# Smaller weighted sums, another buffer for the expert rows, a wait per gate tile and loops of two images in a hybrid attention kernel

## The chip, the cores and the metric

The kernel runs on one core of one Trainium2 chip. The core has five engines with instruction queues of their own: PE (TensorE, matrix products), DVE (VectorE), ACT (ScalarE), POOL (GpSimd) and SP (SyncE, which here only issues DMAs). They run side by side and meet by semaphores: an instruction counts a semaphore up when it is done, and another engine's queue waits for a count. The metric is the device time of one execution in microseconds (us), as the median of several runs. One execution of the kernel before was recorded by the hardware profiler.

## The reference

Sixteen images of 192 channels and 32 × 32 points go through three residual blocks. The first is small in time: a clustering of pooled points, once for all images. Then each point is a token (1024 a picture, 192 wide):

```python
x = x + conv_cluster(group_norm(x))                 # once, ahead of the loop
t = tokens(x)                                       # 16 x 1024 x 192
# attention, with t normalised
q, k, v, g = split(ln(t) @ W_qkvg + b_qkvg)
scores = softmax(q @ k.T * scale)                   # 1024 x 1024
gw = softmax(g @ W_gp); gw = gw @ gw.T              # gate rows, 1024 x 1024
scores = scores * keep_top_values(gw, k=204)        # the 204 largest of each row
t = t + (scores / (scores.sum(-1) + 1e-8) @ v) @ W_proj + b_proj
# mixture of four experts, two of them for each token
p = softmax(ln(t) @ gate_w + gate_b); top2 = top_k(p, 2)
t = t + sum(weight(e) * (gelu(ln(t) @ w1[e] + b1[e]) @ w2[e] + b2[e]) for e in top2)
return image(t)
```

## The kernel before

An image has eight tiles of 128 tokens. Work is pipelined over images. One turn of the loop holds the attention of image i, the first output transposes of image i-2, the tokens and gates of image i+1 (`tokens_and_gates`), and the expert products of image i-1, with the threshold search of image i+1 going on beside them. Each engine's program is written out by hand in its own order. PE, ACT, POOL and DVE each have a loop `Fori(2, LAST)` of 13 turns, one image a turn; SP has no loop, its instructions are unrolled.

**Attention.** For each tile PE makes scores (L659 to L663, five products of split f16 parts), ACT their exponentials (L1260), DVE masks them by the gate (L2047, with a running sum), PE transposes them (L894), ACT and DVE write them as two f16 parts (L1269, L2055), and PE multiplies with the values (L906 to L908). DVE scales the result (L2062 to L2064 prepare the divisor, L2067 applies it to `t`).

**Tokens and gates.** DVE takes variances (L1704, L1707), POOL the reciprocal root by a power (L1344), DVE normalises into `xn` (L1713), PE transposes `xn` into X1 and X2 by way of PSUM, and queries, values and gate rows follow. X1 holds the transposed tokens of the attention norm, X2 those of the norm ahead of the experts. Parts of X2 and `xn` are free at times and then hold other things.

**Experts.** The router's table says to which row of `xs_dram` (a buffer in HBM, two halves taken in turn) each token goes. SP turns X2 back into rows by four DMA transposes (`make_rows`, L430), POOL scatters these rows by indirect DMAs (`scatter`, L1372). SP then loads blocks of 256 rows, transposed, into four slots called `blocks_x` (`load_block`, L434); before, these slots lie in X2, so `move_blocks` waits for `rows_made` and `router_done` of the newer image. PE multiplies them by the expert's weights: up products L659 to L663 into PSUM, ACT adds the bias and applies gelu (L1214), splits (L1205), POOL takes the low part (L1349), down products L698 to L700. There are 11 blocks and 33 up steps an image. SP stores result rows to `ys_dram` (L439).

**Weighted sums.** When the results of image f are stored, POOL gathers each token's two rows with 16 indirect DMAs (L1391) into `y_first` (in the buffer `rows`) and `y_second` (in `h`), multiplies them by the router's weights (L1397) and adds them to the residual `y` (L1399), which SP has loaded (L422). Then POOL copies the next image's table (`keep_table`, L1353 and L1354), makes the bias terms of its blocks (`block_biases`, L1361 to L1367) and goes on to the reciprocal roots of `tokens_and_gates` (L1344).

**Search.** For each row of the gate matrix a threshold is sought that keeps 204 values. Four rounds are shared: DVE counts tiles 0 to 3 (`count`, L1945), ACT tiles 4 to 7 (L1197), and `next_round` waits for ACT's counts. A fifth round counts all tiles on DVE. Ahead of the first round DVE waits until all eight tiles of `gw` have been copied from PSUM by ACT. Where rows stay unsettled, an exact search runs (in two images of this input).

Of the kernel before, what the change touches and what calls it, by code (L numbers as in the profile page):

```python
# [6 lines left out]
F16 = mybir.dt.float16  # L7
# [106 lines left out]
def build(nc, x_in, consts, cW1, cb1, cW2, cb2, alpha, beta, Wqkvg, bqkvg, Wproj, bproj, Wgp,  # L114
# [9 lines left out]
    with ctx:  # L124
# [137 lines left out]
        def place(ap, at, n):  # L262
            return ap[:, at:at + n]
# [61 lines left out]
        y_first = place(rowsf, 0, TILES * CH).rearrange("p (n c) -> p n c", n=TILES)  # L325
        b1_terms = place(h32f, TILES * CH, BLOCKS * HT * EXPERTS).rearrange("p (b j e) -> p b j e", b=BLOCKS, j=HT)
        y_second = place(h32f, 0, TILES * CH).rearrange("p (n c) -> p n c", n=TILES)
        blocks_x, blocks_x1 = ([X[:, k, :].rearrange("p (r n) -> p r n", r=4) for k in range(4)] for X in (X2, X1))
        gw_first, gw_second = (place(gwf, at, TILES * CH).rearrange("p (n c) -> p n c", n=TILES) for at in (0, TILES * CH))
        b1_terms_last = place(gwf, 2 * TILES * CH, BLOCKS * HT * EXPERTS).rearrange("p (b j e) -> p b j e", b=BLOCKS, j=HT)  # L330
        triangle = cst[:, C_TRI:C_TRI + 64].bitcast(F16)
# [38 lines left out]
        def _(sp):  # L370
# [47 lines left out]
            def load_residual(f):  # L418
                sp.wait_ge(s.t2_saved, 16 * (f + 1))
                if f >= 1:  # L420
                    sp.wait_ge(s.ot_done, 4 * f)
                sp.dma_start(y[:, :, :].rearrange("p n c -> p (n c)"), res_dram[f % 2]).then_inc(s.residual_loaded, 16)  # L422

            def make_rows(f, parts=range(4)):
                if f >= 2:
                    sp.wait_ge(s.y_summed, f - 1)
                sp.wait_ge(s.x2t_hi, 4 * (f + 1))
                sp.wait_ge(s.x2t_lo, 4 * (f + 1))
                for r in parts:
                    sp.dma_start_transpose(rows[:, :, r * 128:(r + 1) * 128], X2[:, r, :]).then_inc(s.rows_made, 16)  # L430
# [8 lines left out]
                sp.dma_start(ys_dram[at:at + BLOCK, :].rearrange("(k p) c -> p k c", k=2),  # L439
                             y_rows[:, b % 2, :].rearrange("p (k c) -> p k c", k=2)).then_inc(y_stored[b % 2], 16)  # L440

            def move_blocks(f, newest):
                sp.wait_ge(s.scattered, 16 * PICKS * TILES * (f + 1))
                sp.wait_ge(s.rows_made, 16 * 4 * (newest + 1))
                sp.wait_ge(s.router_done, newest + 1)
                if f >= 1:
                    sp.wait_ge(s.f1_done, STEPS * f)
                for b in range(4):
                    load_block(f, b)
                for b in range(BLOCKS):  # L450
                    if b + 4 < BLOCKS:
                        sp.wait_ge(s.f1_done, STEPS * f + HT // 2 * (b + 1))
                        load_block(f, b + 4)
                    if b >= 1:
                        store_block(f, b - 1)
                store_block(f, BLOCKS - 1)
# [56 lines left out]
            for i in range(1, images):  # L513
                if i < LAST:
                    load_next(i + 1)
                if i >= 3:
                    store_image(i - 3, i - 2)
                keep_residual(i - 1)
                if i >= 2:
                    load_residual(i - 2)  # L520
                make_rows(i - 1)
                if i >= 2:
                    move_blocks(i - 2, i - 1)
# [5 lines left out]
        def _(pe):  # L529
# [410 lines left out]
            def experts_and_scores(i, of_early):  # L940
                def first_scores():
                    pe.wait_ge(s.h_act, STEPS * (i - 1))
                    scores(i, 0)
                    scores(i, 1)

                experts(i - 2, table_next, EARLY, lambda: gates_done(i), first_scores, of_early=of_early)
# [5 lines left out]
            attention(1, None, True)  # L952
            of_early = tokens_and_gates(2, 1)
            experts_and_scores(2, of_early)
            with pe.Fori(2, LAST) as i:
                attention(i, i - 2, True)
                outputs(i - 2, range(0, 2))
                of_early = tokens_and_gates(i + 1, i, i - 2)
                experts_and_scores(i + 1, of_early)
            attention(LAST, LAST - 2, False)  # L960
            outputs(LAST - 2, range(0, 2))
            pe.wait_ge(s.t2_ready, TILES * (LAST + 1))
# [43 lines left out]
        def _(act):  # L1006
# [221 lines left out]
            def experts(f, early, search_image, follows=False, biases=b1_block, beside=None):  # L1228
                act.wait_ge(s.b1_ready, f + 1)
                for p in range(early, STEPS):  # L1230
                    if search_image is not None and p in COUNTS_BEFORE:
                        count_round(search_image, COUNTS_BEFORE[p])
                    expert_step(f, p, early, follows, biases)
                    if p >= HT and p % (HT // 2) == 0:
                        copy_rows(f, p // (HT // 2) - 2, follows)
                    if beside is not None and p % (HT // 2) == HT // 2 - 1:
                        beside(p // (HT // 2) - 2)
                if search_image is not None:
                    act.wait_ge(s.v_lo_done, 4 * (search_image + 1))
                    exps(search_image, 0)  # L1240
                copy_rows(f, BLOCKS - 2, follows)
                copy_rows(f, BLOCKS - 1, follows)
# [51 lines left out]
            attention(1, None, True)  # L1294
            tokens_and_gates(2, 1)
            experts(0, EARLY, 2)
            with act.Fori(2, LAST) as i:
                attention(i, i - 2, True)
                tokens_and_gates(i + 1, i, i - 2)
                experts(i - 1, EARLY, i + 1)  # L1300
            attention(LAST, LAST - 2, False)
            outputs(LAST - 2, range(4))

# [18 lines left out]
        def _(pool):  # L1322
# [58 lines left out]
            def sum_rows(f, table_of, gates_of, images_scattered, images_computed):  # L1381

                pool.drain()
                pool.wait_ge(s.h_lo_done, STEPS * images_computed)
                pool.wait_ge(s.scattered, 16 * PICKS * TILES * images_scattered)
                for k in range(2):
                    pool.wait_ge(y_stored[k], 16 * in_slot(k, 2) * (f + 1))
                g.tensor_tensor(lack[:, :], one_tile[:, :], one_tile[:, :], ALU.mult)
                for k, dst in enumerate((y_first, y_second)):
                    for n in range(TILES):  # L1390
                        g.indirect_dma_start(dst[:, n, :], None, ys_dram,  # L1391
                                             bass.IndirectOffsetOnAxis(table_of[:, TILES * k + n:TILES * k + n + 1], 0)).then_inc(y_gathered[k], 16)
                pool.wait_ge(s.residual_loaded, 16 * (f + 1))
                for k, dst in enumerate((y_first, y_second)):
                    pool.wait_ge(y_gathered[k], 16 * TILES * (f + 1))
                    weight = gates_of[:, TILES * k:TILES * (k + 1)].unsqueeze(2).to_broadcast([128, TILES, CH])
                    g.tensor_tensor(dst, dst, weight, ALU.mult)  # L1397
                    pool.drain()  # L1398
                    last = g.tensor_tensor(y[:, :, :], y[:, :, :], dst, ALU.add)  # L1399
                    pool.drain()  # L1400
                last.then_inc(s.y_summed, 1)

# [60 lines left out]
            keep_table(0)  # L1463
            block_biases(0, gates_next)
            tokens_and_gates(2, 1)
            with pool.Fori(2, LAST) as i:
                experts(i - 2, EARLY, i - 1, i)
                sum_rows(i - 2, table_next, gates_next, i, i - 1)
                keep_table(i - 1)
                block_biases(i - 1, gates_next)  # L1470
                tokens_and_gates(i + 1, i)
            experts(LAST - 2, EARLY, LAST - 1, LAST)
            sum_rows(LAST - 2, table_next, gates_next, LAST, LAST - 1)
            keep_table(LAST - 1)
# [23 lines left out]
        def _(dve):  # L1498
# [444 lines left out]
            def count(n):  # L1943

                settled(v.tensor_scalar(junk[0], gw[:, n, :], thr[:, n:n + 1], None, ALU.is_ge, ALU.add,  # L1945
                                        accum_out=cnt[:, n:n + 1]))
# [20 lines left out]

            def search(i):

                dve.wait_ge(s.gw_ready, TILES * (i + 1))  # L1970
                for r in range(SHARED):
                    for n in range(TILES - ACT_TILES):
                        count(n)
                    next_round(i, r)
                for n in range(TILES):
                    count(n)
                for n in range(3):
                    only_under(n)
                for n in range(TILES):
                    largest(n)  # L1980
                    if n + 3 < TILES:
                        only_under(n + 3)
                dve.drain()
                search_end()
                maxima(i, 0)
                exact_rows(i)
                masked(i, 0)
                maxima(i, 1)
# [108 lines left out]
            search(1)  # L2097
            attention(1, None, True)
            tokens_and_gates(2, 1)
            with dve.Fori(2, LAST) as i:  # L2100
                search(i)
                attention(i, i - 2, True)
                tokens_and_gates(i + 1, i)
            search(LAST)
            attention(LAST, LAST - 2, False)
            second_variance(1)
# [53 lines left out]
```

## Time and profile before

| | |
|---|---|
| median of 3 runs | 3315.94 us |
| these runs | 3308.9 to 3327.32 us |
| the profiled execution | 3318.58 us |
| its span, first to last instruction | 3316.6 us |
| mean granted TensorE clock in it | 0.894 of full speed |
| busy: PE, DVE, ACT, POOL | 77%, 75%, 55%, 49% |
| one turn of the loop, typical | 180.4 to 181.4 us |

Ahead of the first image lie some 190 us of clustering work; after that the span is turns of the loop with a start and an end of the pipeline. In a timeline row the first number is the start in us from the start of the span, the second the length; then come engine, line, operation, what is written and read, and in brackets the idle time of the engine ahead of it and what ended that. "issue" stands where the engine waited for nothing that the profile names. SPq and PEldq are the queues of engines, where DMAs are issued and branches run. The granted clock is a share of full speed; TensorE has two levels, 1.2 and 2.4 GHz.

### The profile page before, as it was taken

The numbers are of one execution on the slowest core, as the hardware profiler recorded it, in microseconds if no ns is written. First come the engines' busy times: TensorE is split into PE (matmuls) and PEld (weight loads), VectorE is DVE, ScalarE is ACT, GpSimd is POOL, SyncE is SP. The second block draws the span as 40 slices with busy tenths as digits, with TensorE's granted clock in tenths as the row PEclk, the third lists the DMA queues.
The fourth block names the chain that finished last, engine by engine and source line by source line (L and its number), as shares of the span: only waits on it lengthen the run. The fifth ranks groups of instructions, "written<-read, shape, count | busy, mean of one in ns | idle before, by whom it ended". The sixth has DMA issues, their size and how long they took to land.

```text
span 3316.6 us, 69844 instructions
## 1 busy us (share of the span) xinstructions
PE 2543.2 (77%) x21920; PEld 2013.5 (61%) x21920; DVE 2499.0 (75%) x5814; ACT 1813.7 (55%) x3547; POOL 1623.5 (49%) x1554
## 2 busy tenths in 40 slices
PE   1551728878888887888688897878888888889786
PEld 1431516756666675767567676757676666767676
DVE  5558887787878788888778787888888787878413
ACT  4232425638374665748374755647483847556454
POOL 0010212646656465656456464656565564646462
PEclk9665868989989898989899998989898998989888
DMA  9102202223141423232141413232322414132333
GB/s 223 34 21 103 64 15 69 65 68 78 41 107 43 94 64 81 67 84 68 38 113 36 104 56 86 66 80 69 85 68 67 88 33 106 54 76 66 76 93 78
DMA packets 358250, 242.58 MB, mean 73 GB/s; under 512 B 276641, under 2 KB 329665, under 8 KB 356674
## 3 DMA queue, kind: packets, MB, share of 16 engines
q1 hardware_dynamic: 322496, 171.45, 22.0%
q0 software_dynamic: 24576, 58.75, 5.6%
q10 hardware_dynamic: 10754, 7.00, 0.9%
q8 instruction: 232, 3.80, 0.5%
q14 instruction: 192, 1.57, 0.2%
HBM read 70.78 MB, written 103.42 MB: 53 GB/s over the span
## 4 chain that ended last, share of the span: by engine, by line
issue 29%; POOL 27%; PE 24%; DVE 7%; POOLq 5%; ACT 3%; DMA 2%; DVEq 1%; ACTq 1%; SPq 0%
POOL h_lo L1349 9%; POOL xs_dram L1372 6%; PE PS L699 3%; PE PS L698 3%; PE PS L700 3%; POOL h L1391 3%; POOL rows L1391 3%; POOLq L1400 2%; PE PS L659 2%; PE PS L660 2%; PE PS L663 2%; PE PS L661 2%; PE PS L662 2%; POOL rstd L1344 2%; POOLq L1398 2%
## 5 line engine op out<-in xcount | busy, mean ns | idle before, releaser
L1349 POOL TENSOR_TENSOR h_lo<-h,h_hi 128x512 f16<-128x512 f32 x495 | 623.9, 1272 | 478.4 <-ACT h_hi L1205 470.3
L1214 ACT ACTIVATE h<-PS,b_block 128x256 f32<-128x256 f32 x990 | 420.7, 484 | 258.1 <-PE PS L663 246.8
L1945 DVE TENSOR_SCALAR_CACHE_REDUCE scr<-gw,PS 128x1024 f16<-128x1024 f32 x384 | 492.2, 1282 | 83.6 <-ACT gw L1181 54.6
L699 PE MATMUL PS<-W2hl,h_hi 128*128 x2112 | 535.3, 253 | 0.0
L698 PE MATMUL PS<-W2hl,h_hi 128*128 x2112 | 534.5, 253 | 0.0
L700 PE MATMUL PS<-W2hl,h_lo 128*128 x2112 | 533.7, 253 | 0.0
L1269 ACT CAST WT<-PS 128x512 f16<-128x512 f32 x256 | 137.6, 589 | 458.3 <-PE PS L894 458.3
L659 PE MATMUL PS<-X,W1hi 128*128 128x256 f16 x1056 | 295.7, 280 | 54.0 <-DMA X<-xs_dram 51.5
L906 PE MATMUL PS<-V,WT 128*128 128x192 f16 x1024 | 263.7, 258 | 95.7 <-issue 90.4
L1205 ACT CAST h_hi<-h 128x512 f16<-128x512 f32 x528 | 316.4, 645 | 0.0
L1197 ACT ACTIVATE scr<-gw,nthr 128x1024 f16<-128x1024 f32 x256 | 295.8, 1155 | 22.4 <-DVE nthr L1954 16.2
L660 PE MATMUL PS<-X,W1lo 128*128 128x256 f16 x1056 | 296.2, 280 | 0.0
L661 PE MATMUL PS<-X,W1hi 128*128 128x256 f16 x1056 | 295.7, 280 | 0.0
L662 PE MATMUL PS<-X,W1st 128*128 128x256 f16 x1056 | 295.3, 280 | 0.0
L663 PE MATMUL PS<-X,W1st 128*128 128x256 f16 x1056 | 294.9, 279 | 0.0
L1372 POOL DMA_INDIRECT xs_dram<-rows,table x256 | 253.5, 990 | 50.5 <-issue 50.5
L907 PE MATMUL PS<-V,WT 128*128 128x192 f16 x1024 | 263.9, 258 | 0.0
L908 PE MATMUL PS<-V,WT 128*128 128x192 f16 x1024 | 263.9, 258 | 0.0
L659 PE MATMUL PS<-X,Q 128*128 128x512 f16 x256 | 101.7, 397 | 182.2 <-ACT E L1260 132.7
L2047 DVE SCALAR_TENSOR_TENSOR E<-gw,kth,E 128x1024 f32<-128x1024 f32 x128 | 194.9, 1523 | 57.1 <-issue 57.1
L1260 ACT ACTIVATE E<-PS,negm 128x1024 f32<-128x1024 f32 x128 | 144.0, 1125 | 162.4 <-DVE negm L2043 162.2
L699 PEld LDWEIGHTS PS<-W2hl,h_hi 128*128 128x128 f16 x2112 | 211.6, 100 | 18.0 <-issue 0.6
(418 smaller groups left out, 7067.6 us busy)
## 6 DMA issues: line engine op xcount, KB each, us to landing
ys_dram<-y_rows SPq DMA_DIRECT2D x176, 192.0 KB, 2.3
res_dram<-t SPq DMA_DIRECT2D x15, 768.0 KB, 6.5
y<-res_dram SPq DMA_DIRECT2D x14, 768.0 KB, 8.9
x_main<-x SPq DMA_DIRECT2D x16, 512.0 KB, 4.0
out<-o_main SPq DMA_DIRECT2D x15, 512.0 KB, 3.0
gw<-x SPq DMA_DIRECT2D x8, 768.0 KB, 8.3
xs_dram<-rows SPq DMA_DIRECT2D x5, 1024.0 KB, 8.9
rem<-x SPq DMA_DIRECT2D x16, 256.0 KB, 4.3
```

Source lines behind the costliest of these rows:

```text
L659: mm(o, lh, rh, start=True, stop=False)
L660: mm(o, ll, rh, start=False, stop=False)
L661: mm(o, lh, rl, start=False, stop=False)
L662: mm(o, lr, rr, start=False, stop=False)
L663: return mm(o, both_rests, rr2, start=False, stop=True)
L698: mm(o, h_hi[:, b % 2, j // 2, tok], w_hi, start=False, stop=False)
L699: mm(o, h_hi[:, b % 2, j // 2, tok], w_lo, start=False, stop=False)
L700: last = mm(o, h_lo[:, b % 2, j // 2, tok], w_hi, start=False, stop=j == HT - 1)
L1214: last = a(h32[:, p % 4, m], PS[:, up_bank(p, early), m], ACT.Gelu, bias=biases[:, b, j:j + 1], scale=1.0 / (S_X * S_W))
L1349: g.tensor_tensor(h_lo[:, b % 2, c, :], h32[:, p % 4, :], h_hi[:, b % 2, c, :], ALU.subtract).then_inc(s.h_lo_done, 1)
L1372: g.indirect_dma_start(xs_dram, bass.IndirectOffsetOnAxis(table[:, TILES * k + n:TILES * k + n + 1], 0), rows[:, n, :], None).then_inc(s.s ...
L1945: settled(v.tensor_scalar(junk[0], gw[:, n, :], thr[:, n:n + 1], None, ALU.is_ge, ALU.add, accum_out=cnt[:, n:n + 1]))
```

## The change

Four things are changed.

1. `sum_rows` does its work tile by tile: where one multiplication and one addition of 128 × 1536 stood for each of the two gathered buffers, eight of 128 × 192 stand now. The drains between them stay.
2. The slots `blocks_x` lie in the buffer of `xn` and no longer in X2. The loads of blocks 0 and 1 move into `first_blocks`, which SP runs ahead of `make_rows`. It waits until the rows of that image are scattered, until PE has made the transposes of `xn` that were to be made (`x2t_done`, `xt_done`), and until the up steps of the image before are done. `move_blocks` goes on with blocks 2 and 3.
3. `search` waits for the gate rows of one tile at a time, in the first round, and no longer for all eight ahead of it.
4. The loops of PE, ACT, POOL and DVE hold two images a turn: image 2 is taken out in front, and six turns of two follow.

```diff
-        blocks_x, blocks_x1 = ([X[:, k, :].rearrange("p (r n) -> p r n", r=4) for k in range(4)] for X in (X2, X1))
+        blocks_x = [place(xnf, 512 * k, 512).bitcast(F16).rearrange("p (r n) -> p r n", r=4) for k in range(4)]
+        blocks_x1 = [X1[:, k, :].rearrange("p (r n) -> p r n", r=4) for k in range(4)]
...
-            def move_blocks(f, newest):
+            def first_blocks(f, newest):
                 sp.wait_ge(s.scattered, 16 * PICKS * TILES * (f + 1))
-                sp.wait_ge(s.rows_made, 16 * 4 * (newest + 1))
-                sp.wait_ge(s.router_done, newest + 1)
+                sp.wait_ge(s.x2t_done, 4 * (newest + 1))
+                sp.wait_ge(s.xt_done, 4 * (newest + 2))
                 if f >= 1:
                     sp.wait_ge(s.f1_done, STEPS * f)
-                for b in range(4):
+                for b in range(2):
+                    load_block(f, b)
+
+            def move_blocks(f, newest):
+                for b in range(2, 4):
                     load_block(f, b)
...
+                if i >= 2:
+                    first_blocks(i - 2, i - 1)
                 make_rows(i - 1)
                 if i >= 2:
                     move_blocks(i - 2, i - 1)
...
-            with pe.Fori(2, LAST) as i:
+            def one_image(i):
                 attention(i, i - 2, True)
                 outputs(i - 2, range(0, 2))
                 of_early = tokens_and_gates(i + 1, i, i - 2)
                 experts_and_scores(i + 1, of_early)
+            one_image(2)
+            with pe.Fori(0, (LAST - 3) // 2) as pair:
+                one_image(2 * pair + 3)
+                one_image(2 * pair + 4)
...
-                    weight = gates_of[:, TILES * k:TILES * (k + 1)].unsqueeze(2).to_broadcast([128, TILES, CH])
-                    g.tensor_tensor(dst, dst, weight, ALU.mult)
+                    for n in range(TILES):
+                        weight = gates_of[:, TILES * k + n:TILES * k + n + 1].to_broadcast([128, CH])
+                        g.tensor_tensor(dst[:, n, :], dst[:, n, :], weight, ALU.mult)
                     pool.drain()
-                    last = g.tensor_tensor(y[:, :, :], y[:, :, :], dst, ALU.add)
+                    for n in range(TILES):
+                        last = g.tensor_tensor(y[:, n, :], y[:, n, :], dst[:, n, :], ALU.add)
                     pool.drain()
...
-                dve.wait_ge(s.gw_ready, TILES * (i + 1))
                 for r in range(SHARED):
                     for n in range(TILES - ACT_TILES):
+                        if r == 0:
+                            dve.wait_ge(s.gw_ready, TILES * i + n + 1)
                         count(n)
```

The loops of ACT, POOL and DVE change as PE's does.

The first place is POOL's queue in the loop, from the gathers of the result rows to the copy of the next table. Before it reads:

```order
L1391 DMA rows<-ys_dram,table_next 128x192 x8
L1391 DMA h<-ys_dram,table_next 128x192 x8
L1393 REGISTER_ALU
L1395 REGISTER_ALU
L1397 TENSOR_TENSOR rows<-rows,gates_next 128x1536
L1399 TENSOR_TENSOR y<-y,rows 128x1536
L1397 TENSOR_TENSOR h<-h,gates_next 128x1536
L1399 TENSOR_TENSOR y<-y,h 128x1536
L1353 COPY table_next<-table 128x27
```

After the change the same stretch (of the image in front of the loop) is:

```order
L1406 DMA rows<-ys_dram,table_next 128x192 x8
L1406 DMA h<-ys_dram,table_next 128x192 x8
L1413 TENSOR_TENSOR rows<-rows,gates_next 128x192 x8
L1416 TENSOR_TENSOR y<-y,rows 128x192 x8
L1413 TENSOR_TENSOR h<-h,gates_next 128x192 x8
L1416 TENSOR_TENSOR y<-y,h 128x192 x8
L1368 COPY table_next<-table 128x27
```

The order of the kinds is the same, and each of the four rows has become eight instructions.

The second place is SP's queue for one image, from the stores of an output to the stores of result rows (`t` and `y` are the residual, X2 prints as X). Before:

```order
L402 DMA out<-o_main 128x1024
L403 DMA out<-rem 64x1024
L416 DMA res_dram<-t 128x1536
L422 DMA y<-res_dram 128x1536
L430 DMA_TRANSPOSE rows<-X 128x8x128 x4
L434 DMA_TRANSPOSE X<-xs_dram 128x4x256 x6
L439 DMA ys_dram<-y_rows 128x2x192
```

After:

```order
L403 DMA out<-o_main 128x1024
L404 DMA out<-rem 64x1024
L417 DMA res_dram<-t 128x1536
L423 DMA y<-res_dram 128x1536
L435 DMA_TRANSPOSE xn<-xs_dram 128x4x256 x2
L431 DMA_TRANSPOSE rows<-X 128x8x128 x4
L435 DMA_TRANSPOSE xn<-xs_dram 128x4x256 x4
L440 DMA ys_dram<-y_rows 128x2x192
```

Two of the block loads have moved ahead of the four transposes that make the rows, and all of them write `xn`.

## Rows read from the trace of the kernel before

**Rows 1.** The profile page: its first line, and the chain that ended last

```profile
span 3316.6 us, 69844 instructions
...
issue 29%; POOL 27%; PE 24%; DVE 7%; POOLq 5%; ACT 3%; DMA 2%; DVEq 1%; ACTq 1%; SPq 0%
```

**Rows 2.** Waits of PE, 660 to 3050 us: total us, times, longest

```profile
PE PS L906 <- issue: 79.0, 14, 7.6
...
PE PS L659 <- DMA X<-xs_dram: 46.2, 13, 4.6
...
PE PS L659 <- issue: 31.8, 13, 2.8
```

**Rows 3.** Timeline of PE: one image without sums beside it, then the typical turn

```profile
510.32 0.24 PE L906 MATMUL PS<-V,WT 128*128 128x192 f16 x1 [1.84 <-issue]
...
1438.69 0.32 PE L906 MATMUL PS<-V,WT 128*128 128x192 f16 x1 [6.58 <-issue]
...
1480.79 0.28 PE L659 MATMUL PS<-X,W1hi 128*128 128x256 f16 x1 [3.18 <-DMA X<-xs_dram]
```

**Rows 4.** Timeline of POOL in that turn, 1424.7 to 1453 us

```profile
1425.93 2.77 POOL L1397 TENSOR_TENSOR rows<-rows,gates_next 128x1536 f32<-128x1536 f32 x1
1430.17 3.43 POOL L1399 TENSOR_TENSOR y<-y,rows 128x1536 f32<-128x1536 f32 x1 [1.47 <-issue]
...
1436.63 3.42 POOL L1399 TENSOR_TENSOR y<-y,h 128x1536 f32<-128x1536 f32 x1
1440.20 1.00 POOL L1353 COPY table_next<-table 128x27 int32<-128x27 int32 x1
...
1441.53 2.18 POOL L1361 TENSOR_TENSOR h<-b_col,gates_next 128x24 f32<-128x24 f32 x11 [0.16 <-issue]
...
1450.95 1.04 POOL L1344 TENSOR_TENSOR rstd<-rstd,half_exp 128x4 f32<-128x4 f32 x1 [6.08 <-DVE rstd L1707]
```

**Rows 5.** Timeline of DVE in that turn, 1417 to 1455 us

```profile
1421.06 0.15 DVE L2062 SCALAR_TENSOR_TENSOR den<-esum,msum 128x2 f32<-128x2 f32 x1
...
1428.52 1.27 DVE L2047 SCALAR_TENSOR_TENSOR E<-gw,kth,E 128x1024 f32<-128x1024 f32 x1
...
1431.09 2.53 DVE L2062 SCALAR_TENSOR_TENSOR den<-esum,msum 128x2 f32<-128x2 f32 x1
...
1438.50 2.63 DVE L2047 SCALAR_TENSOR_TENSOR E<-gw,kth,E 128x1024 f32<-128x1024 f32 x1
...
1453.12 1.25 DVE L1713 TENSOR_SCALAR xn<-t,mv,rstd 128x192 f32<-128x192 f32 x4
```

**Rows 6.** Timeline of POOL in three other turns

```profile
902.06 1.04 POOL L1344 TENSOR_TENSOR rstd<-rstd,half_exp 128x4 f32<-128x4 f32 x1 [5.46 <-DVE rstd L1707]
...
1075.58 3.15 POOL L1361 TENSOR_TENSOR h<-b_col,gates_next 128x24 f32<-128x24 f32 x11 [0.16 <-issue]
...
1089.25 1.04 POOL L1344 TENSOR_TENSOR rstd<-rstd,half_exp 128x4 f32<-128x4 f32 x1 [9.36 <-DVE rstd L1707]
...
1645.91 1.04 POOL L1344 TENSOR_TENSOR rstd<-rstd,half_exp 128x4 f32<-128x4 f32 x1 [18.52 <-DVE rstd L1707]
```

**Rows 7.** Timeline of SP's queue in the typical turn, 1463 to 1482 us

```profile
1465.71 9.18 SPq L430 DMA_TRANSPOSE rows<-X  x4
1476.87 5.27 SPq L434 DMA_TRANSPOSE X<-xs_dram  x4
```

**Rows 8.** Waits of DVE, 660 to 3050 us: total us, times, longest

```profile
DVE PS L1951 <- ACT scr L1197: 48.0, 39, 1.9
...
DVE scr L1945 <- ACT gw L1181: 39.6, 13, 3.1
DVE WT L1895 <- ACT WT L1170: 38.6, 13, 4.8
```

**Rows 9.** Windows view, 1438.7 to 1443.9 us: length, busy PE to POOL, clock

```profile
1438.70:1443.90 5.20, 5.20 (x33) 4.89 (x34) 3.22 (x4) 0.32 (x1) 4.75 (x15) 0.55 0.00 0
```

**Rows 10.** Line view, PE's loop branch L955: count, ns min/median/max, first and last start

```profile
L955 PEldq COMPARE_BRANCH  x13: 83/3981/4177, 849.9 to 3047.6; - x13
```

More of the change, by code:

```diff
@@ L1296, in _, with one_image @@
             experts(0, EARLY, 2)
-            with act.Fori(2, LAST) as i:
+            def one_image(i):
                 attention(i, i - 2, True)
@@ L1300, in _ @@
                 experts(i - 1, EARLY, i + 1)
+            one_image(2)
+            with act.Fori(0, (LAST - 3) // 2) as pair:
+                one_image(2 * pair + 3)
+                one_image(2 * pair + 4)
             attention(LAST, LAST - 2, False)
@@ L1465, in _, with one_image @@
             tokens_and_gates(2, 1)
-            with pool.Fori(2, LAST) as i:
+            def one_image(i):
                 experts(i - 2, EARLY, i - 1, i)
@@ L1471, in _ @@
                 tokens_and_gates(i + 1, i)
+            one_image(2)
+            with pool.Fori(0, (LAST - 3) // 2) as pair:
+                one_image(2 * pair + 3)
+                one_image(2 * pair + 4)
             experts(LAST - 2, EARLY, LAST - 1, LAST)
@@ L2099, in _, with one_image @@
             tokens_and_gates(2, 1)
-            with dve.Fori(2, LAST) as i:
+            def one_image(i):
                 search(i)
@@ L2103, in _ @@
                 tokens_and_gates(i + 1, i)
+            one_image(2)
+            with dve.Fori(0, (LAST - 3) // 2) as pair:
+                one_image(2 * pair + 3)
+                one_image(2 * pair + 4)
             search(LAST)
```

## The prediction, made before the changed kernel ran

> **What bounds the kernel now.** The page comes first: no engine is near full, and the chain of work that ended last is split between time in which an engine waited for nothing visible, POOL and PE [rows 1]. Shares cannot price this change, so I went to PE's waits over the steady part, which name what holds the matmuls back. Three of them lie where the diff works: L906 by "issue", 14 waits; the first up step by the DMA of X, 13 waits; the first scores of a loop turn by "issue", 13 waits [rows 2]. Then one loop turn, 1399.3 to 1580.4 us, was read engine by engine.
>
> The wait at L906 has no releaser by name: PE stands 6.58 us ahead of it, against 1.84 us in an image with no sums beside it [rows 3]. POOL's and DVE's rows of the same microseconds explain it. POOL runs two multiplications and two additions of 128×1536, from 1425.93 to 1440.05 [rows 4]. In that time DVE's L2062, which takes 0.15 us elsewhere, takes 2.53 and ends 0.02 us after POOL's first addition; a later L2047 takes 2.63 instead of 1.27 and ends 1.08 after POOL's second [rows 4, 5]. Such a DVE operation that meets a running POOL operation waits for all of it, and PE's attention waits for DVE. It holds the other way too: the addition at 1430.17 started 1.47 us late, behind the L2047 that ran until 1429.79.
>
> The second thing to see is that POOL itself is nearly the last. After its sums come table copies, bias terms (L1361 on) and then the reciprocal root L1344, on which the normalisation DVE L1713 rests. L1344 waited 6.08 us for DVE in this image [rows 4]. In ten of the 14 images with sums that wait lies between 5.4 and 6.2 us (5.46 is the smallest), in two it is 9.4, in two (those with an exact search) 18.5 or more [rows 6]. So POOL has some 6 us to spare, and no more.
>
> **Part 1, sums by tile.** Four operations and their drains become 32 of 128×192. No row shows such a piece. Its price is bounded by a line through rows: eleven operations of 24 elements took 2.18 us, 0.198 each; an addition of 1536 takes 3.42 to 3.43 and a multiplication 2.77 [rows 4]. Between them 192 elements give 0.198 + 168/1512 × 3.23 = 0.557 for an addition, 0.484 for a multiplication. 16 × (0.557 + 0.484) = 16.7, with four drains of about 0.1 us 17.1 us. Then DVE gets in between the pieces: eleven short operations took 3.15 us instead of 2.18 where one L2047 ran beside them, so POOL paid 0.97 [rows 4, 6]. L2047 comes 8 times in an attention of some 45 us (the turn's start to L1713, less the stall), so about four fall into 20 us: 4 us. The sums take S = 17.1 + 4 = 21 us where they took 14.1. Lower end: 18 us, if DVE's holds fall mostly into POOL's own gaps. Upper end: 24.6, with 0.6 for every piece and 1.33 for every hold.
>
> On PE and DVE the stall goes: 6.58 − 1.84 = 4.7 us, and the 5.20 us of work behind it no longer run at a granted clock of 0.55 [rows 9], near 1.2 GHz, after PE has stood still: 5.20 × 0.45 = 2.3 more, 7.0 us in this image. Over all 14 the waits sum to 79.0 [rows 2], so (79.0 − 14 × 1.84) + 14 × 2.3 = 85 us. What is late next is POOL. Its sums end at 1425.93 + 21 = 1446.9; copies and biases take 4.8 from there to 1444.87 now, 4.0 when the copy L1353 of 27 elements no longer stands behind DVE and takes the 0.2 of a 24-element operation instead of 1.00 [rows 4]; L1344 would start at 1450.9, end near 1452.0, and L1713 start near 1452.2 instead of 1453.12 [rows 5]. So 0.9 of the 7.0 us is kept in a typical image: 10 × 0.9 = 9; in the two images with 9.4 us of slack 0.9 + 3.4 = 4.3 each; in the two with the exact search the stall of 4.7 goes and part of the clock, about 5 each. Sum: −28 us. Each further us of S costs some 10.5 us of the kernel (ten images in full, two in part), and each us less gives as much, until the stall is gone in full.
>
> **Part 2, rows in xn.** The four slots of the expert rows leave X2, so SP need not wait for the four transposes that read X2; blocks 0 and 1 are issued ahead of them. Now, behind the load of y, four transposes are issued from 1465.71 on for 9.18 us, and block 0 goes out at 1476.87 [rows 7]; PE stands for it from 1477.61 to 1480.79 [rows 3], so it lands 3.9 us after its issue. After the change it goes out where the transposes do now, 12 us before it is needed; the 8 us over the 3.9 cover the load that it now rides behind. The four transposes move back by two issues, 5.27/4 × 2 = 2.6 us [rows 7]; they would be out by 1477.5, no engine's waits name them now, and the scatter that reads their rows comes after the router's tables, which no transposed row feeds: hidden. Uncovered it would be 2.6 us an image. All 46.2 us of the wait [rows 2] go on PE, but DVE follows closely: its L1895, on the same path to the gates, waited 38.6 us in 13 images, 3.0 each, for what PE's earlier start brings forward [rows 8], and has its own work up to there. I take −38.6; the bounds are 30 (a fifth given back where the load of y and the block share the DMA engines) and 46.2.
>
> **Part 3, counts.** DVE waited 3.1 us an image for the last of eight gate rows [rows 8]. With a wait per tile it starts earlier, but the round ends when ACT has counted its four tiles, and DVE already waits for that, 48.0 us in 39 rounds [rows 8]. ACT's own counts start after its last copy of a gate row, as now. In the loop the gain is 0; in images 0 and 1, where nothing runs beside it, I take half a count of some 1.3 us, 0.7 each: −1.4 us.
>
> **Part 4, loops of two.** PE's taken back-edge costs 4.0 us on its queue and the untaken one 0.083 [rows 10]; PE stood 31.8 us in 13 turns for it, 2.4 to 2.8 each [rows 2]. Seven of twelve go: 7 × 2.6 = 18 us on PE. But PE then is 2.6 us earlier into an attention whose end is set by POOL's chain, which starts at the end of the preceding down steps and has no branch in it. Cover: that chain. I count 0; without the cover it is 18. The other engines branch while they wait.
> The Trainium skill, "Advanced Engine Details and Errata", Control Flow Timing, gives a compare-and-branch about 108 ns. The row's taken branch is 37 times that, its untaken one near it; by the page's figure the seven turns would be worth under 1 us anywhere, by the row's up to 18 where POOL is not last.
>
> **Sum.** −38.6 − 28 − 1.4 + 0 = −68 us. The profiled run took 3318.58 us (span 3316.6), 2.6 above the median of 3315.94. 3318.6 − 68 = 3250.6, and against the median **3248 us**.
>
> **Rivals.**
> (A) POOL does not become last: pieces near 0.42 us, or the holds hidden, S up to 15. Then the whole 85 us are kept, with parts 2 and 3 125, and the turns show too, up to 143: 3173 to 3191. For it: the line through L1361 may price the fixed part too high, since those operations are chained to small reads. Against: 32 fixed parts of 0.198 alone are 6.3 us where there were four.
> (B) Only part 2 pays, and not all of it: at S of 23.5 to 26 POOL is so late that the sums give nothing or take up to 25 us back: 3274 to 3300. For it: each piece may meet a DVE operation, the small ones too. Against: then nearly all of the eight L2047 would have to fall into the sums.
> (C) Slower: POOL's chain of sums, biases and root grows past all that the other parts give, because many pieces lose a turn to DVE. −68 + 10.5 × (S − 21) is zero at S = 27.5, which with the four holds is 0.72 us a piece; at 0.87 a piece, S = 32, it is +47: 3363. For it: the addition that started 1.47 us late [rows 4]; 32 starts give 32 such chances. Against: an attention has only eight L2047.
> (D) It does not do what it says: block 0 lands no sooner, held behind the load of y, and POOL's lateness takes all that the attention gains: 3305 to 3316. For it: the large load and the block share the DMA engines. Against: 12 us of lead.
>
> **How the numbers follow.** Forecast 0.56 (3217 to 3274, from S = 18 to 23.5), A 0.15, B 0.14, C 0.07, D 0.08. The range runs from 3170 to 3292: the forecast, A, and two thirds of B, 0.8; C, D and B's upper end are left out. A measurement of this kernel can tell 0.5%, 16.6 us, from no change. Faster by that: forecast, A and B, 0.85; within it: D, 0.08; slower: C, 0.07.
>
> **What would show it.** In the changed kernel PE's gap ahead of L906 should fall to about 2 us, DVE's L2062 to 0.15 to 0.7. POOL's sums should last 18 to 23 us, its wait ahead of L1344 go to about zero in typical images, and DVE's normalisation then name POOL's root as its releaser. PE's wait for the DMA of X should be gone and DVE's wait for ACT's WT with it; six loop branches on PE instead of 13. The forecast is wrong if L1344 still waits over 2 us for DVE (A), if S is over 24 (B or C), or if block 0 still lands after PE wants it (D).

## The result and the profile after

| | before | changed |
|---|---|---|
| median | 3320.03 us (5 runs) | 3298.08 us (5 runs) |
| ratio | | 0.9934, 95% interval 0.9906 to 0.9962 |
| span of the profiled execution | 3316.6 us | 3296.3 us |
| granted clock | 0.894 | 0.890 |

The change makes the kernel faster by 22 us, or 0.7%. The forecast was 68 us, and the measured time lies 6 us above the upper end of the range.

To see where the 68 us went I cut each turn into three stretches by rows of the timelines: from the end of the last down product of an image to the start of the normalisation (L1713 before, L1734 after); from there to the first L700 (L707 after) of the next image's down products; from there to their end. The table gives their means in the profiled executions over eleven images (1 to 12, without the one with an exact search), as worked out from these rows.

| us a turn | end of down products to normalisation | to the first down product | to the last one | turn |
|---|---|---|---|---|
| before | 53.09 | 50.94 | 78.07 | 182.10 |
| changed | 51.58 | 51.04 | 79.04 | 181.65 |

The first stretch holds the sums. It fell by 1.5 us, and over all 14 images by 25.7. The second holds the load of block 0, and should have fallen by 3; it has not moved. The third grew by 1 us, and there it is PE's clock: in the turn in which it starts at 1859.1 us the windows view gives PE 73.3 busy us at a granted clock of 0.96, in the one at 1879.0 us before 71.6 at 0.98, while PE's waits there sum to nearly the same (6.6 and 6.5 us). Why the clock falls more often there was not traced.

POOL in a typical turn of the changed kernel, by its timeline, 1409 to 1438 us (these rows answer to rows 4):

```profile
1410.53 4.59 POOL L1413 TENSOR_TENSOR rows<-rows,gates_next 128x192 f32<-128x192 f32 x8
1416.59 5.44 POOL L1416 TENSOR_TENSOR y<-y,rows 128x192 f32<-128x192 f32 x8 [1.46 <-issue]
1422.17 4.74 POOL L1413 TENSOR_TENSOR h<-h,gates_next 128x192 f32<-128x192 f32 x8
1427.05 4.44 POOL L1416 TENSOR_TENSOR y<-y,h 128x192 f32<-128x192 f32 x8
1431.64 0.20 POOL L1368 COPY table_next<-table 128x27 int32<-128x27 int32 x1
...
1435.78 2.08 POOL L1359 TENSOR_TENSOR rstd<-rstd,half_exp 128x4 f32<-128x4 f32 x2
```

The sums take 20.96 us, from 1410.53 to 1431.49 (14.12 before), and the root follows the biases with no wait. DVE now waits for it, which it did not in the loop before. The list of DVE's waits, 660 to 2950 us (total us, times, longest), has:

```profile
DVE xn L1734 <- POOL rstd L1359: 45.8, 11, 5.3
```

PE's waits have moved. In the changed kernel, 660 to 3050 us, in the same columns (they answer to rows 2):

```profile
PE PS L660 <- DVE xn L1737: 91.3, 47, 6.0
...
PE PS L833 <- issue: 31.5, 13, 2.9
PE PS L913 <- issue: 30.9, 13, 2.8
```

The wait of L906, now L913, fell from 79.0 to 30.9 us; PE ends its attention earlier and stands longer for the normalised tokens instead (91.3 us, 62.6 before at L653). The wait for the DMA of X is gone altogether. In its place stands L833 with 31.5 us in 13 images, the product of the gate moments with WT (L826 before), of which the same turn shows this, by PE's timeline:

```profile
1466.55 1.06 PE L820 MATMUL PS<-cst,pg 128*128 128x128 f32 x8 [0.96 <-DVE Q L1883]
...
1473.68 0.49 PE L833 MATMUL PS<-moments,WT 64*128 64x50 f16 x8 [2.92 <-issue]
```

DVE's timeline of the same microseconds names what PE waited for, the last copy of WT's low part:

```profile
1467.73 0.90 DVE L1791 TENSOR_SCALAR sel<-mg 128x32 f16<-128x32 f32 x1
...
1470.37 0.19 DVE L1797 TENSOR_TENSOR mg<-mg,gs 128x32 f32<-128x32 f32 x1
1470.64 0.69 DVE L1916 TENSOR_TENSOR WT<-PS,WT 128x512 f16<-128x512 f32 x1
1471.40 1.02 DVE L1917 COPY WT<-WT 64x512 f16<-64x512 f16 x1
1472.45 0.69 DVE L1916 TENSOR_TENSOR WT<-PS,WT 128x512 f16<-128x512 f32 x1
1473.22 0.37 DVE L1917 COPY WT<-WT 64x512 f16<-64x512 f16 x1
```

Before, L1895 (now L1916) stood 2.65 us idle until 1487.53, 34.4 us after the normalisation. Now it starts 33.8 us after it, with no idle time: 0.6 us earlier. This turn is one of the latest of the eleven; in their mean the copies start 33.0 us after the normalisation instead of 34.7, 1.7 us earlier where 3 were counted on. The idle time was filled by two things. POOL's first low parts of the hidden rows come with the early block, and they now meet DVE's chain:

```profile
1467.44 1.16 POOL L1364 TENSOR_TENSOR h_lo<-h,h_hi 128x512 f16<-128x512 f32 x1 [3.64 <-ACT h_hi L1216]
1471.12 2.31 POOL L1364 TENSOR_TENSOR h_lo<-h,h_hi 128x512 f16<-128x512 f32 x2 [2.52 <-ACT h_hi L1216]
```

The selection L1791 ends with the first of them, and the copy L1917 runs while the other two do. The line view shows that it is so in most images; first the changed kernel, then the one before (times in ns: shortest, median, longest):

```profile
L1791 DVE TENSOR_SCALAR sel<-mg x16: 181/903/910, 387.0 to 3139.9; 128x32 f16<-128x32 f32 x16
```

```profile
L1770 DVE TENSOR_SCALAR sel<-mg x16: 180/181/902, 393.2 to 3158.8; 128x32 f16<-128x32 f32 x16
```

The other thing is DVE's own router arithmetic, which before was done ahead of its wait for ACT: the selection starts no earlier than it did (30.2 us after the normalisation in the mean, 29.9 before), and the six operations behind it now end right at L1916. And PE, having stood 2.92 us, goes on at half its clock. The windows view (last columns: granted clock, DMA share, GB/s):

```profile
1474.40:1476.70 2.30, 2.30 (x16) 1.58 (x13) 1.84 (x9) 0.00 (x1) 0.39 (x1) 0.50 0.00 0
```

This is so in all eleven turns, and it takes the rest. L833 starts 35.7 us after the normalisation instead of 37.0, 1.3 us earlier, but from there to the first row of the down products (L705, before L698) it is 15.1 us where it was 13.7. Ahead of L833 PE stood 1.8 to 2.9 us, and the clock of the 3 us behind it was 0.50 to 0.63; before, PE did not stand there and the clock was 1.00. So about half of the 3 us was lost on DVE ahead of L833, and the other half on PE's clock behind it.

### The profile page after: what moved, and what is told of

Its sections match the earlier page's. It is cut to its first block, busy times and chain, and to the rows that moved or that the text cites. A ratio compares the mean times of both kernels' runs of the same rounds, so it can differ in the third digit from the quotient of the medians.

```text
span 3296.3 us, 69783 instructions
## 1 busy us (share of the span) xinstructions
PE 2548.6 (77%) x21920; PEld 2019.8 (61%) x21920; DVE 2430.7 (74%) x5814; ACT 1809.1 (55%) x3547; POOL 1714.9 (52%) x1946
## 4 chain that ended last, share of the span: by engine, by line
POOL 35%; issue 25%; PE 24%; DVE 7%; ACT 4%; POOLq 2%; DVEq 2%; DMA 2%; ACTq 1%; SPq 0%
POOL h_lo L1364 10%; POOL xs_dram L1387 6%; POOL y L1416 4%; POOL rows L1406 3%; POOL h L1406 3%; PE PS L706 3%; PE PS L705 3%; PE PS L707 3%; PE PS L666 2%; POOL rows L1413 2%; PE PS L667 2%; PE PS L668 2%; PE PS L670 2%; PE PS L669 2%; POOL h L1413 2%
## 5 line engine op out<-in xcount | busy, mean ns | idle before, releaser
L705 PE MATMUL PS<-W2hl,h_hi 128*128 x2112 | 536.4, 254 | 0.0
L707 PE MATMUL PS<-W2hl,h_lo 128*128 x2112 | 535.1, 253 | 0.0
L1208 ACT ACTIVATE scr<-gw,nthr 128x1024 f16<-128x1024 f32 x256 | 295.8, 1155 | 20.8 <-DVE nthr L1975 14.6
L913 PE MATMUL PS<-V,WT 128*128 128x192 f16 x1024 | 256.9, 251 | 42.6 <-issue 38.1
L915 PE MATMUL PS<-V,WT 128*128 128x192 f16 x1024 | 257.0, 251 | 0.0
L914 PE MATMUL PS<-V,WT 128*128 128x192 f16 x1024 | 256.9, 251 | 0.0
L670 PE MATMUL PS<-xn,W1st 128*128 128x256 f16 x924 | 256.0, 277 | 0.0
L669 PE MATMUL PS<-xn,W1st 128*128 128x256 f16 x924 | 256.0, 277 | 0.0
L668 PE MATMUL PS<-xn,W1hi 128*128 128x256 f16 x924 | 256.0, 277 | 0.0
L667 PE MATMUL PS<-xn,W1lo 128*128 128x256 f16 x924 | 255.8, 277 | 0.0
L666 PE MATMUL PS<-xn,W1hi 128*128 128x256 f16 x924 | 255.3, 276 | 0.0
L2069 DVE SCALAR_TENSOR_TENSOR E<-gw,kth,E 128x1024 f32<-128x1024 f32 x128 | 185.0, 1445 | 56.0 <-issue 56.0
```

What stands on the lines that cost most here:

```text
L666: mm(o, lh, rh, start=True, stop=False)
L667: mm(o, ll, rh, start=False, stop=False)
L668: mm(o, lh, rl, start=False, stop=False)
L669: mm(o, lr, rr, start=False, stop=False)
L670: return mm(o, both_rests, rr2, start=False, stop=True)
L705: mm(o, h_hi[:, b % 2, j // 2, tok], w_hi, start=False, stop=False)
```

## The experiments

**The parts one by one.** Three kernels are the one before with a single part of the change; a fourth is the changed one without the rows in `xn`.

The sums alone (the diff of part 1, nothing else):

> The kernel before with the sums by tile alone. The theory: the sums gave what the prediction's second term said, some 26 us, and the rows in xn gave nothing in the end, so this run comes out like the whole change: 3290 to 3300 us. Rival 1 (the rows in xn pay 39 us, and the two-image loops or the late POOL give most of it back): the sums alone give 0 to 10 us, 3308 to 3320. The sums last 21 us in both; the first root of POOL starts without a wait in typical images by the theory.

Measured: 3291.93 us, ratio 0.9913 (0.9888 to 0.9939), some 29 us faster. The sums take 21.0 us, the root does not wait in typical images. The sums alone give all that the change gives, and the prediction's 28.

The expert rows in `xn` alone (part 2):

> The kernel before with the expert rows in xn and blocks 0 and 1 issued early, nothing else. The theory: PE's wait for the DMA of X goes (46 us to near 0), but DVE and a lower clock take its place ahead of the gate forms, so the time moves by less than 8 us: 3308 to 3324. Rival 1: 30 to 39 us faster, 3277 to 3290. Rival 2 (the early loads disturb the load of the residual): slower by 5 to 15 us.

Measured: 3342.91 us, ratio 1.0054 (1.0021 to 1.0087), slower by 18 to 22 us; none of the three ranges holds the time. PE's wait for the DMA is gone, and the second stretch is shorter, but by 0.9 us only (50.01). The first grew by 3.9 us (56.99). These means are of the profiled execution, which took 3358.18 us. In the first stretch the whole-tensor sums still stand, and now meet the attention at a worse point. The timelines of DVE and then of POOL in a typical turn of this kernel:

```profile
1436.90 4.40 DVE L2054 SCALAR_TENSOR_TENSOR E<-gw,kth,E 128x1024 f32<-128x1024 f32 x1
...
1449.12 3.25 DVE L2071 TENSOR_SCALAR rden<-rden 128x2 f32<-128x2 f32 x1
```

```profile
1437.44 2.76 POOL L1404 TENSOR_TENSOR rows<-rows,gates_next 128x1536 f32<-128x1536 f32 x1
1441.67 3.44 POOL L1406 TENSOR_TENSOR y<-y,rows 128x1536 f32<-128x1536 f32 x1 [1.47 <-issue]
```

The masking of a tile is held by POOL's first multiplication, the divisor by the last addition; the normalisation comes 3.9 us later. It is so in nearly every image and not in two as before: a masking of 4.38 to 4.40 us stands in nine turns of this kernel and in two of the one before. What whole-tensor sums cost depends on where in the attention they fall. Why they fall worse here was not tried further.

The loops of two alone (part 4):

> The kernel before with two images a turn on PE, DVE, ACT and POOL, nothing else. The theory (POOL's chain or the stalled attention sets the end, the branch is covered): within 8 us of before. Rival 1: it costs 10 to 30 us (code of a longer loop comes in late). Rival 3: it gives the 18 us by which PE stands less.

Measured: 3315.50 us, ratio 0.9984 (0.9968 to 1.0001): no difference that can be told from none.

The changed kernel without part 2:

> The changed kernel with the expert rows back in X2 (loads behind the transposes that make rows); sums by tile, counts and loops stay. The theory: as fast as the changed kernel within 8 us, 3290 to 3306, with PE's wait for the DMA of X back at some 3 us an image. Rival 1: slower than the changed kernel by 30 to 39 us, 3328 to 3337.

Measured: 3298.05 us, ratio 0.9934 (0.9912 to 0.9957): the time of the changed kernel (3298.08). PE waits 47.6 us for the DMA of X again, in 13 images. Taking 47 us of waiting off PE gave nothing. In the list of PE's waits:

```profile
PE PS L659 <- DMA X<-xs_dram: 47.6, 13, 5.0
```

Part 3 had no run of its own.

**What stands behind the DMA wait.** Two kernels change the changed one at a single place, a third takes the second of them without the rows in `xn`. In the first POOL lets DVE pass:

```diff
                 if soon:
+                    pool.wait_ge(s.pt_lo, 2 * (i + 1))
                     for p in range(HT // 2):
                         low_hidden(f - 1, p)
```

> The changed kernel, but POOL's first three low parts of the expert's hidden rows wait until DVE has the low parts of the gate factors (WT, L1916 and L1917) ready. Theory H (POOL's low parts, which the early block lets run in the midst of DVE's router chain, hold DVE's two-input operations): DVE's L1791, L1796 and L1917 go back to 0.2 to 0.3 us, PE's wait ahead of the gate forms (L833, 2.4 us an image) shrinks by over 1 us, and the time falls by 10 to 25 us against the changed kernel, ratio to before 0.986 to 0.990. Theory C (DVE is late by its own length and by PE's lower clock, not by POOL): the wait moves by under 0.5 us and the time by under 6 us, ratio 0.992 to 0.996.

Measured: 3269.43 us, ratio 0.9841 (0.9815 to 0.9866), 29 us less than the changed kernel where 10 to 25 were expected. DVE's selection takes 0.18 us in every image, the wait at L833 falls to 16.0 us, the second stretch to 48.87. POOL's low parts were half of the new wait. PE now stands 1.0 to 1.4 us there. In four of the eleven turns the clock still falls to 0.50 to 0.59 behind it, and the way to the first down product takes 14.8 to 14.9 us; in the other seven it stays at 1.00, and it takes 13.6 to 13.7. In the list of PE's waits:

```profile
PE PS L833 <- issue: 16.0, 13, 1.4
```

In the second, the six operations of DVE that make the router's shares (L1792 to L1797), whose result only the tables need, go behind the gate statistics:

```diff
                 if f is not None:
-                    places(f, RANK_BANK)
+                    router_shares(f)
+                    places(f, RANK_BANK)
```

> The changed kernel, with the six DVE operations that make the router's shares (mg and gs, 1.7 us) moved from ahead of the low parts of the gate factors to behind the gate statistics. Theory (DVE's own chain is what took the place of the DMA wait): PE's wait at L833 falls by some 1.7 us and the stretch from the normalisation to the first down product from 51.0 to about 49.5 us; 13 images times 1.5 = 20 us less, ratio 0.985 to 0.990. Rival (the gate rows and ACT set that stretch whatever DVE does): ratio 0.992 to 0.996, the stretch within 0.4 us of 51.0.

Measured: 3248.04 us, ratio 0.9782 (0.9755 to 0.9809). This is 50 us under the changed kernel, where 20 were expected. The second stretch is 46.85 us, 4.2 shorter. PE's timeline of a typical turn:

```profile
2172.62 0.36 PE L833 MATMUL PS<-moments,WT 64*128 64x50 f16 x8 [0.20 <-issue]
```

The wait is all but gone (2.5 us in 13 images), although only 1.7 us of work were moved: the copies of WT now fall between POOL's operations and are not held (0.29 us each), so that L833 starts 2.7 us earlier than in the changed kernel. And PE, not having stood, works on at the full clock in all eleven turns: from L833 to the first down product it is 13.65 us instead of 15.13, which is the other 1.5 us. The windows view, as above:

```profile
2173.10:2174.40 1.30, 1.30 (x20) 1.12 (x16) 0.78 (x3) 0.85 (x3) 1.30 (x2) 1.00 0.00 0
```

Then the same without the rows in `xn`, to see what these are worth once DVE is out of the way:

> The changed kernel with the router's shares behind the gate statistics, and the expert rows back in X2 with their loads behind the four transposes. Theory (the early blocks are worth their price as soon as DVE's router chain no longer ends last): slower than with the rows in xn by 2.5 to 3.5 us an image, 33 to 45 us, ratio 0.988 to 0.992. Rival (moving the shares gives its gain with or without the early blocks): ratio 0.977 to 0.981.

Measured: 3307.31 us, ratio 0.9966 (0.9939 to 0.9992). Against 0.9782 the early blocks are worth 1.8%, some 59 us, more than the 45 expected at most and more than the 48.2 us that PE waits for the DMA of X in this kernel. Without the early blocks the moved shares help nothing (0.9934 with the shares in their old place), since DVE waits there anyway: its L1913 waits 62.3 us for ACT's WT. The two changes pay only together: 0.9934 with neither, 0.9934 with the rows alone, 0.9966 with the shares alone, 0.9782 with both. In the list of DVE's waits of the kernel without the rows:

```profile
DVE WT L1913 <- ACT WT L1174: 62.3, 13, 6.6
```

**What stands behind the sums.** Biases behind the roots, where POOL waits some 4.6 us for DVE's normalised tokens:

```diff
                         reciprocal_root(rstd1, s.ln1_var, i, half, s.rstd1_ready)
+                    if with_biases:
+                        block_biases(f - 1, gates_next)
...
                 keep_table(i - 1)
-                block_biases(i - 1, gates_next)
-                tokens_and_gates(i + 1, i)
+                tokens_and_gates(i + 1, i, True)
```

> The changed kernel, with POOL's bias terms behind its four reciprocal roots of an image, where it waits for DVE's normalised tokens anyway. Theory (POOL's chain of sums, biases and roots is the last of the attention): the normalisation comes some 4 us earlier in every typical image, 13 x 3 to 4 = 40 to 52 us less than the changed kernel, ratio 0.978 to 0.982. Rival (PE's or DVE's attention is as late as POOL): the gain ends after 1 us, ratio 0.990 or more.

Measured: 3259.75 us, ratio 0.9809 (0.9782 to 0.9837): 38 us less than the changed kernel where 40 to 52 were expected, the first stretch 48.17 us instead of 51.58. POOL's chain was the last there.

Sums in pieces of two tiles:

> The changed kernel, with the sums in pieces of two tiles (16 operations of 128 x 384). Theory: the sums take 17.5 to 18.5 us instead of 21, DVE is held by at most 0.9 us at a time, and 10.5 us of the kernel come with each us: 25 to 35 us less than the changed kernel, ratio 0.983 to 0.986. Rival (longer pieces stall DVE and PE again by as much): ratio 0.992 to 0.998.

Measured: 3288.22 us, ratio 0.9891 (0.9863 to 0.9920), some 10 to 14 us less than the changed kernel, between what the theory and the rival had. The sums take 17.6 us, as expected, but in the profiled execution, which took 3298.43 us, the first stretch is shorter by 0.56 us only: POOL waits for DVE again, 1.7 us in the mean, and PE's wait for DVE's masked tiles (L901) rose from 29.6 to 47.4 us. Longer pieces give on POOL and take on DVE.

**Together.** Shares and biases both moved:

> The changed kernel with the router's shares behind the gate statistics and the bias terms behind the reciprocal roots. The two stand in different stretches of a turn (normalisation to first down product; end of the down products to the normalisation). If they are independent, as the theory has it, the gains of 50 and 38 us add: ratio 0.964 to 0.970. If one bound is behind both (DVE's work of a turn), ratio 0.973 to 0.978.

Measured: 3210.98 us, ratio 0.9671 (0.9617 to 0.9724). 3298 − 50 − 38 = 3210: the gains add. Stretches 48.76, 47.02 and 78.74 us. This is the fastest kernel here, 3.3% under the one before.

The same with one image a turn:

> As the kernel with both moves, but with one image a turn on PE, ACT, POOL and DVE. Theory (POOL's chain no longer covers PE's branch once the bias terms are out of it): 5 to 18 us slower than with two images a turn. Rival (still covered): within 5 us.

Measured: 3213.58 us, ratio 0.9673 (0.9623 to 0.9723): no difference, though POOL is hardly last any more: in the kernel with both moves and two images a turn DVE waits 3.1 us in all for its root. The cover of the branch is another one, see below.

And with POOL held back besides:

> As the kernel with both moves, and POOL's first three low parts wait for DVE's low parts of the gate factors besides. Theory (PE's wait at L833 is gone, so what POOL holds there is no longer waited for): within 6 us of the kernel without that wait. Rival (DVE is still held ahead of the gate forms): another 10 to 25 us less.

Measured: 3221.36 us, ratio 0.9696 (0.9643 to 0.9749): 10 us more by the medians, where within 6 was expected; the two ratios lie in each other's intervals. No further gain shows there.

## Why the prediction was wrong

**The sums: right, in price and mechanism.** S of 21 us was worked out from a line through rows of other shapes; 20.9 to 21.3 is measured (22.1 in the two images with an exact search). POOL becomes the last, as said; the root's wait goes from some 6 us to none in typical images. −28 us was the term, −25.7 stands in the first stretch of the changed kernel, and the part alone measures −29. By its parts: 6.2 us in ten images (9 forecast), 9.7 in the two with more slack (8.6), 9.8 in the two with the exact search (10).

That S fits so well is in part luck. The pieces and what DVE took from them come to 19.2 us in the turn shown, where 20.7 were counted; the rest is a gap of 1.46 us ahead of the first addition, which the sum left out. It is the 1.47 us of [rows 4], read there as POOL being held by a masking of DVE. That reading was wrong: the gap is 1.46 to 1.47 us in all 14 images before, also in the one at 682.76 us, where no masking ran beside it, and it stands in the changed kernel too. What makes it was not tried.

**The rows in xn: this step failed.** It read: "All 46.2 us of the wait ... go on PE, but DVE follows closely: its L1895 ... waited 38.6 us in 13 images ... and has its own work up to there. I take −38.6". The 46.2 us went, and nothing came of it: the stretch took 50.94 us before and 51.04 after, and the kernel takes 3298 us with the rows in `xn` and without. DVE's wait of some 3 us was taken for time to be had in full. But DVE had router arithmetic ahead of it that began no earlier than before, and its operations were free only as long as POOL's low parts came after them; the early block brings these forward too, onto DVE's operations. The bound that the text set (30 to 46.2) had no place for that. Of the 3 us an image 1.7 were had where DVE's copies start and 1.3 at L833. The second step that failed is the clock, for which this term had no entry: PE stood at L833 for the 2.4 us that it no longer stood at the DMA, and the half clock behind that stand took 1.5 us more. That DVE's chain and the stand it makes are the cause is shown by the kernels that remove them (0.9841 and 0.9782).

All the signs that the prediction named for these parts came: PE's wait for the DMA of X and DVE's wait for ACT's WT were gone. None of them looked at what stands between these waits and the first down product.

The Trainium skill, "SBUF — State Buffer", Who interferes with whom, has a shared port pair of DVE and GpSimd that is locked for a whole instruction, also by DVE operations in a two-port mode with one input. The rows agree: the copy L1917 has one input and took up to 1.02 us beside a low part, 0.29 without. By that sentence the stretch behind the wait should have been searched for POOL's operations before it was given a price.

**Counts: −1.4 forecast.** In images 0 and 1 PE's first wait for an exponential fell from 64.58 to 63.78 us and from 64.07 to 63.26: 1.6 us, too small for the whole to show; with the loops of two alone the two waits stay at 64.59 and 64.05. In the loop the time moved from one wait of DVE to the other, as the term had it: in the changed kernel without the rows in `xn`, DVE's wait ahead of its counts is 20.8 us where it was 39.6, and its wait for ACT's counts 71.4 where it was 48.0 (660 to 3050 us).

**Turns: 0 forecast, and 0 measured, but the cover was another.** The text named POOL's chain and 18 us without it. With that chain out of the way (both moves) two images a turn still give nothing. In a turn without a branch PE begins at once and then stands for the next tile's exponential:

```profile
1386.16 0.38 PE L666 MATMUL PS<-X,Q 128*128 128x512 f16 x1
...
1391.38 0.59 PE L666 MATMUL PS<-X,Q 128*128 128x512 f16 x1 [2.02 <-ACT E L1271]
```

ACT's exponential waits for DVE's maximum, and that for the masking L2069, ahead of which DVE has a pause of its own of 3.6 us, in this kernel as before. So 2.0 of the branch's 2.5 us come back five microseconds later. The lists say the same of all turns, 660 to 3050 us: PE's first scores waited 31.8 us by "issue" and 1.2 for ACT's exponential before, 13.6 and 18.4 in the changed kernel. That the masking sets it was read from rows; no run moved it.

**The rivals.** The time lies in the band of rival B, but B's mechanism (sums of 23.5 to 26 us) did not occur; of D the early load without profit came, but not by D's mechanism, as block 0 landed in time. No rival had DVE's router chain in it.

## What to carry to other kernels

An engine's wait does not say what its end brings: here the same 47 us were worth nothing in one kernel and 50 to 59 us in another. Up to the next wait, look at what the other engines still have to do, at who shares a port with them there, at what the earlier start brings forward on that port, and at where PE then stands, as its clock adds to the price of a stand. Where a wait is removed and nothing is gained, look for the new wait a few microseconds further on; here 1.7 us of work moved behind it turned a gain of nothing into one of 50 us. And take means over all turns: where DVE's copies start, the turn shown above gained 0.6 us, the mean turn 1.7. A long operation of one engine that holds another is better cut, but its length has to be paid on its own chain, and what else stands on that chain (here the bias terms) can be moved before the pieces are made coarser.

## What was not expected of the hardware

A DVE operation whose row starts ahead of POOL's can still be the one that waits: with the rows in `xn` alone L2054 started at 1436.90, POOL's multiplication 0.54 us later, and the masking ended 1.1 us after it, with 4.40 us instead of 1.3. The Trainium skill, "SBUF — State Buffer", SBUF: two separate sides, has the one that starts first get the shared pair; by the starts of these two rows it would be the masking. But POOL was not idle when the masking's row began: its last gather ran from 1436.47 to 1437.42, and the multiplication followed at once. Whether that decided it was not tried. And PE's clock made a short stand dear: after 2.92 us without work PE ran 16 matmuls in 2.30 us at 0.50, where the kernel with the shares moved ran 20 in 1.30 us at 1.00.
